# Moving the second chunk's keys and maximum, the first falls, the output weights' load and the head moments in a recurrent layer with an FP4 feed-forward

**Profiler page.** How to read it: one execution, slowest core, us unless ns; L and a number is a source line. 1 busy time by engine, 2 the same in 40 slices (tenths; PEclk the granted TensorE clock), 3 DMA queues, 4 the chain that set the end, 5 groups by cost and what they waited for, 6 DMA issues and landing times.

```text
span 905.7 us, 10973 instructions; the slowest of 8 cores (890.9 to 905.7 us)
## 1 busy us (share of the span) xinstructions
PE 697.6 (77%) x3266; PEld 321.7 (36%) x3266; DVE 768.2 (85%) x608; ACT 593.6 (66%) x526; POOL 312.8 (35%) x279
## 2 busy tenths in 40 slices
PE   0000276999998229999999999999995985499997
PEld 0000032444443005844444444444442432144443
DVE  5999995899999999799999999999999996664533
ACT  6996975888888635877777787777775733612111
POOL 4752022555554301134434444444435410111210
PEclk9999997999999659999999999999998997699999
DMA  9995335743333699866868787778679799999992
GB/s 213 193 261 127 96 96 108 118 71 35 35 35 106 172 208 241 192 145 153 211 157 219 155 200 165 183 188 203 160 159 247 193 209 281 265 204 293 322 298 88
DMA packets 215739, 158.65 MB, mean 175 GB/s; under 512 B 179824, under 2 KB 180592, under 8 KB 215680
## 3 DMA queue, kind: packets, MB, share of 16 engines
q1 hardware_dynamic: 178736, 110.39, 52.8%
q0 software_dynamic: 34640, 36.80, 18.6%
q10 hardware_dynamic: 2304, 10.75, 3.9%
HBM read 92.37 MB, written 36.70 MB: 143 GB/s over the span
## 4 chain that ended last, share of the span: by engine, by line
DVE 41%; issue 20%; PE 17%; DMA 9%; ACT 5%; SPq 4%; POOL 3%; DVEq 1%; ACTq 0%; POOLq 0%
DVE QO L1296 10%; PE P L1333 10%; DVE AM L1274 10%; DVE RA L1286 4%; PE P L609 3%; DMA woS<-woT 3%; DVE GA L767 3%; PE P L1144 3%; SPq L1045 3%; DMA wdT<-QO 2%; DVE RH L755 2%; DVE am L456 2%; DVE WS L782 2%; DVE kmax L378 2%; POOL DK L582 2%
## 5 line engine op out<-in xcount | busy, mean ns | idle before, releaser
L1160 PE MATMUL P<-wT,xqT 128*128 128x512 bf16 (+1 forms) x1536 | 307.7, 362 | 14.6 <-ACT sE L1206 12.4
L1160 PEld LDWEIGHTS P<-wT,xqT 128*128 128x128 bf16 x1536 | 150.1, 98 | 171.7 <-issue 20.9
L1333 PE MATMUL P<-wdT,hqT 128*128 128x512 bf16 x704 | 158.5, 388 | 27.6 <-ACT FS L1257 12.6
L1182 ACT ACTIVATE XB<-XB,big 128x2048 f32<-128x2048 uint16 (+2 forms) x56 | 110.7, 1977 | 72.0 <-DVE XB L1288 47.4
L609 PE MATMUL P<-mix_k,wk 128*128 128x512 bf16 x256 | 59.0, 390 | 108.2 <-DVE mix_k L495 107.6
L1274 DVE TENSOR_REDUCE AM<-XB 128x128 f32<-128x2048 f32 (+2 forms) x56 | 125.6, 2242 | 13.2 <-DMA XB<-wd 12.4
L1296 DVE SCALAR_TENSOR_TENSOR QO<-QU,SA 128x2048 bf16<-128x2048 bf16 (+2 forms) x56 | 127.5, 2276 | 9.9 <-ACT QU L1187 9.9
L1288 DVE SCALAR_TENSOR_TENSOR XB<-XB,RA 128x2048 f32<-128x2048 f32 (+2 forms) x56 | 126.2, 2254 | 5.8
L1187 ACT ACTIVATE QU<-XB,nbig 128x2048 uint16<-128x2048 f32 (+2 forms) x56 | 110.6, 1975 | 8.4 <-DVE QO L1296 0.4
L1099 POOL TENSOR_TENSOR XB<-GS,sE 128x768 f32<-128x768 f32 x44 | 80.8, 1836 | 100.9 <-DVE QO L1296 100.8
L1333 PEld LDWEIGHTS P<-wdT,hqT 128*128 128x128 bf16 x704 | 69.8, 100 | 116.1 <-issue 37.5
(11 more groups left out here) (115 smaller groups left out, 867.3 us busy)
## 6 DMA issues: line engine op xcount, KB each, us to landing
XB<-wg SPq DMA_DIRECT2D x22, 512.0 KB, 4.6
XB<-wu SPq DMA_DIRECT2D x22, 512.0 KB, 4.7
hqT_d<-HT POOLq DMA_DIRECT2D x44, 256.0 KB, 3.1
xt<-x SPq DMA_DIRECT2D x16, 512.0 KB, 8.3
s_d<-sR POOLq DMA_DIRECT2D x16, 512.0 KB, 6.2
XB<-wd SPq DMA_DIRECT2D x16, 512.0 KB, 5.0
xL<-x SPq DMA_DIRECT2D x32, 256.0 KB, 8.0
sL<-s_d POOLq DMA_DIRECT2D x32, 256.0 KB, 7.4
```

The costliest lines, as they stand in the source:

```text
L1160: last = pe.matmul(ps[:, 1024 * g + w * a:1024 * g + w * (a + 1)], xqT[:, D * (ti + a) + 128 * j:D * (ti + a) + 128 * (j + 1)], wT[n % 3][ ...
L1182: act.activation(XB[q % NXB][:, 0:NW[q]], XB[q % NXB][:, :].bitcast(U16)[:, 1:2 * NW[q]:2], AF.Identity, bias=big[:, 0:1], scale=UP).then_ ...
L1333: last = pe.matmul(bank(k), hqT[i][:, 128 * n:128 * (n + 1)], wdT[:, D * n + HF * q:D * n + HF * (q + 1)], start=(n == 0), stop=(n == NNC ...
```

**Timings so far.**

| what | value |
|---|---|
| median of 3 runs | 910.98 us (909.04 to 915.19) |
| the profiled execution | 907.05 us; span of its slowest core, core 1, 905.7 us |
| spans of the 8 cores | 890.9 to 905.7 us |
| VectorE (DVE) busy | 768.2 us, 85% of the span |
| TensorE (PE) busy | 697.6 us, 77% |
| ScalarE (ACT) busy | 593.6 us, 66% |
| GpSimd (POOL) busy | 312.8 us, 35% |
| three mix additions on VectorE with GpSimd idle, from 115.24 us | 3.50 us |
| distance of the scans of one chunk to those of the next, from 191.10 us on | 21.6 us |
| distance of the quantising jobs on VectorE, 376 to 670 us | 8.19 us |
| transfer share, core 1: 166 to 296 us; 316 to 345; 345 to 376; 676 to 811 | 0.45; 0.93; 0.99; 0.99 |
| load of the output weights, from 306.96 us | 27.88 us |

**Task.**

```python
xn = layernorm(x)                                  # no gain or bias
def mix(t): return xn * t + shift(xn) * (1 - t)    # shift: previous row
r, k, v = mix(tr) @ W_r.T, mix(tk) @ W_k.T, mix(tv) @ W_v.T
def step((a, b), (kt, vt)):                        # scan over the 2048 rows, w = -exp(decay)
    wk = kt + u; p = maximum(b, wk)
    out = (exp(b-p)*a + exp(wk-p)*vt) / (exp(b-p) + exp(wk-p) + 1e-8)
    p2 = maximum(b + w, kt); e1 = exp(b+w-p2); e2 = exp(kt-p2)
    return (e1*a + e2*vt, p2 + log(e1 + e2 + 1e-8)), out
rwkv = sigmoid(r) * outs
s = normalise_per_head(rwkv, over rows and the 64 of the head) @ W_o.T
def q(t): fp4 quantise and dequantise in blocks of 16, scale = max|block| / 6
def ffn(t): h = silu(q(t) @ q(w_gate).T) * (q(t) @ q(w_up).T); return q(h) @ q(w_down).T
out = x + s * silu(ffn(xn))                        # w_gate, w_up: 2816 x 1024
```

**Patch.**

- `keys(1)` is issued ahead of `values(0, 1)`; the second chunk's maximum is taken on VectorE after the 22nd mix instead of between the first two scans; the clamps of the first chunk stand one mix earlier on ScalarE, and those of the second chunk ahead of `betas(0)`.
- The two falls of the first chunk are made by VectorE, after the 19th mix, and no longer by GpSimd.
- The load of the output weights is issued by GpSimd at the last chunk once its keys are made, not after all chunks. It writes the same place in the memory (the first half of the mixes for the keys).
- The reciprocal is parted from `scaled`; on VectorE the head moments come ahead of the first scaling, and the second job's maxima and scales behind the normalisation of the heads.

```diff
@@ -190,4 +190,8 @@
     xqs = sb("xqs", [128, D], BF16)
 
+    nc.sbuf_base = base_m
+    woT = sb("woS", [128, NCh * D], BF16)
+    base_xb = nc.sbuf_base
+
     XW = S + OFF
     nc.sbuf_base = base0
@@ -267,4 +271,5 @@
     NH = 2 * NCh
 
+    wo_in = sem("wo_in")
     gst_ready = sem("gst_ready")
     heads_summed = sem("heads_summed")
@@ -355,6 +360,5 @@
             if m < NCh:
                 act.wait_ge(diff_ready, m + 1)
-            if m == 2 * NCh + 5:
-                act.wait_ge(edge_set2, 1)
+            if m == 2 * NCh + 4:
                 clamped(0)
                 clamped(1)
@@ -382,4 +386,11 @@
 
 
+    def fall_of_first(h):
+        lo = HS * h
+        if h == 0:
+            vec.wait_ge(edge_set2, 1)
+        vec.wait_ge(y_ready, h + 1)
+        vec.tensor_sub(DK[h][:, :], KY[:, lo:lo + HS], KY[:, lo + 1:lo + 1 + HS]).then_inc(fall_ready, 1)
+
     def head_sums():
         vec.wait_ge(rw_squared, NH)
@@ -549,4 +560,9 @@
             if m == 2 * NCh - 1:
                 maxima(0)
+            if m == 2 * NCh + 2:
+                fall_of_first(0)
+                fall_of_first(1)
+            if m == 2 * NCh + 5:
+                maxima(1)
 
     def load_w(c, ws="kvr"):
@@ -576,8 +592,5 @@
             lo = HS * (n % 2)
             pool.wait_ge(y_ready, n + 1)
-            if n == 0:
-                pool.wait_ge(edge_set2, 1)
-            if n >= 2:
-                pool.wait_ge(sum_ready, n - 1)
+            pool.wait_ge(sum_ready, n - 1)
             pool.tensor_tensor(DK[n % 2][:, :], KY[:, lo:lo + HS], KY[:, lo + 1:lo + 1 + HS],
                                OP.subtract).then_inc(fall_ready, 1)
@@ -590,6 +603,11 @@
         for c in range(NCh):
             n = 2 * c
-            fall(n)
-            fall(n + 1)
+            if c == NCh - 1:
+                pool.wait_ge(k_done, NH)
+                pool.dma_start(woT[:, :].rearrange("p (c d) -> p c d", c=NCh),
+                               woT_h.ap().rearrange("(c p) d -> p c d", p=128)).then_inc(wo_in, 16)
+            if c >= 1:
+                fall(n)
+                fall(n + 1)
             if c + 2 < NCh:
                 pool.wait_ge(k_done, n + 2)
@@ -644,6 +662,6 @@
         keys(0)
         values(0, 0)
-        values(0, 1)
         keys(1)
+        values(0, 1)
         receptances(0)
         receptances(1)
@@ -702,7 +720,7 @@
         falls(0)
         falls(1)
-        betas(0)
         clamped(2)
         clamped(3)
+        betas(0)
         opened(0)
         betas(1)
@@ -797,5 +815,4 @@
 
         rho_scan(0)
-        maxima(1)
         rho_scan(1)
         factor(0)
@@ -840,7 +857,5 @@
     wdT = sb("wdT", [128, NNC * D], BF16)
     NXB = 3
-    nc.sbuf_base = base_m
-    woT = sb("woS", [128, NCh * D], BF16)
-    base_xb = nc.sbuf_base
+    nc.sbuf_base = base_xb
     XB = [sb(f"XB{b}", [128, 2048]) for b in range(NXB)]
     end_xb = nc.sbuf_base
@@ -914,5 +929,4 @@
             eng.wait_ge(q_out[i % 3], outs(i))
 
-    wo_in = sem("wo_in")
     s_done = sem("s_done")
     s_moved = sem("s_moved")
@@ -1079,8 +1093,4 @@
 
     def pool_G():
-        pool.wait_ge(k_done, NH)
-        pool.dma_start(woT[:, :].rearrange("p (c d) -> p c d", c=NCh),
-                       woT_h.ap().rearrange("(c p) d -> p c d", p=128)).then_inc(wo_in, 16)
-
         def s_stores(k):
             for a in range(2):
@@ -1281,8 +1291,11 @@
                               OP.max).then_inc(scale_ready, 1)
 
-        def scaled(q):
+        def inverses(q):
             nb = NW[q] // 16
             vec.wait_ge(scale_ready, q + 1)
             vec.reciprocal(RA[q % 2][:, 0:nb], SA[q % 2][:, 0:nb]).then_inc(rinv_ready, 1)
+
+        def scaled(q):
+            nb = NW[q] // 16
             vec.wait_ge(rinv_ready, q + 1)
             vec.scalar_tensor_tensor(blocks(XB[q % NXB], 0, nb), blocks(XB[q % NXB], 0, nb), P63,
@@ -1300,11 +1313,13 @@
         scales(0)
         head_sums()
-        scaled(0)
+        inverses(0)
         head_moments()
-        maxima(1)
-        scales(1)
+        scaled(0)
         head_scales()
         for c in range(NCh):
             normed(c)
+        maxima(1)
+        scales(1)
+        inverses(1)
         scaled(1)
         products(0)
@@ -1312,4 +1327,5 @@
             maxima(q)
             scales(q)
+            inverses(q)
             scaled(q)
             products(q - 1)
```

More of the change, by code:

```diff
@@ L645, in pe_S @@
         values(0, 0)
+        keys(1)
         values(0, 1)
-        keys(1)
         receptances(0)
@@ L1301, in vec_G @@
         head_sums()
+        inverses(0)
+        head_moments()
         scaled(0)
-        head_moments()
-        maxima(1)
-        scales(1)
         head_scales()
```

**After the run.** Faster: a run takes 1.1% less time than it did.

| | before | after |
|---|---|---|
| median of 13 runs | 910.19 us (902.12 to 920.42) | 906.98 us (893.91 to 938.31) |
| the profiled execution | 907.05 us | 898.63 us |
| span of its slowest core | 905.7 us | 897.4 us (core 2) |
| median of its 8 core spans | 896.8 us | 889.7 us |

The ratio of the compared runs is 0.989, with a 95% interval of 0.9849 to 0.9931: 10.0 us less than 910.19 us (6.3 to 13.7). Executions in which the cores of one die were granted a lower TensorE clock are left out of the ratios, but not of the medians, which is why the medians differ by only 3.2 us; five of six executions of the changed kernel in the last experiment were such, and its ratio of 1.0163 can't be used.

The account below looks back on a forecast made before the run. VectorE's idle stretches in the recurrence and second transition were taken to matter: 4.8 + 5.1 = 9.9 us on the slowest core, 4.8 + 3.2 = 8.0 on one such as core 0; from 910.98 to 901.2 us, range 894 to 908.

Parts of the forecast that it names:

- The recurrence: Start of the recurrence: earlier maximum and clamps let TensorE begin the receptances and the gated product 4.8 us earlier.
- the shift is carried through the chunks: Chunks after the recurrence: every chunk moves by the same 4.8 us, as the repeating chunk pattern is unchanged.
- The second transition: Output weights loaded at the last chunk are there in time; VectorE's wait for the rounding goes, keeping 3.2 to 5.1 us.
- the fifth rounding would be ready in time: Second transition: first gate product ends at about 353 us, so VectorE works without a gap through the quantisation.
- The order of the head moments: Moving the head moments and the first scaling only trades places on VectorE: 0.
- The tail: End of the kernel, transfers nearly saturated: should merely start earlier.
- The other side: Early 4 MB weight load and the tail's saturated transfers give back everything and 3 us more: 914 us; chance of slower 0.04.
- the second term: The second transition's share of the sum: 5.1 us on the slowest core, 3.2 on a core such as core 0.

Follow-up runs that it names:

- the last experiment: The changed kernel again, beside the early load alone and the recurrence alone on one chip; changed kernel's ratio 1.0163, not usable, its profiled execution 900.07 us.
- the recurrence part alone: Changed kernel's keys, maximum, clamps and falls, with output weights' load and head-moment order as in the kernel before; ratios 0.9987 and 0.9946 of the kernel before.

**Why the prediction was right, with one step over-stated.**

**Main cause.** The kernel became 1.1% faster (ratio 0.989, 0.9849 to 0.9931, 10.0 us) because VectorE, the engine that bounds it, reaches its long run of quantising jobs earlier, by two independent gains. First, the second chunk's maximum amid the mixes lets the clamps free the accumulator before the mixes end: the second chunk's first scan stands 42.7 us behind the first maximum instead of 47.7. Second, the output weights arrive before the normed heads, so that the projections start 8.2 us behind the first quantising job instead of 18.5 and the first gate product 36.4 instead of 41.1; this shortens the first to the eighth job from 66.1 to 63.8 us in one execution and 62.4 in another. Each of the two distances moved alone when its part was made alone. In the times, the early load alone took the kernel to 0.9931 of before (0.9879 to 0.9983); the recurrence part alone to 0.9987 and 0.9946 in two comparisons, whose intervals both hold no change, so that its gain is shown by the traces and not by the times.

**The recurrence, forecast 4.8 us: right, in size and in mechanism.** The forecast was that an earlier maximum lets the clamps free the accumulator, so that TensorE starts the receptances as soon as the mixes end. The forecast had the mixes end 1.9 us later and the receptances start 4.8 us earlier. The traces show 1.5 us later (19.2 instead of 17.7 us behind the first maximum) and 4.9 us earlier. With the maximum alone put back the receptances went 3.3 us later. With the falls put back on GpSimd, three mixes took 6.90 us again instead of 3.50, and the receptances came 1.1 us later: so the two falls, 2.35 us together on the busiest engine, cost less than they did on the idle one. The Trainium skill, page "GPSIMD Engine Reference", section "1. Specifications", says that GpSimd shares its SBUF interfaces with VectorE and contends with VectorE instructions that have two SBUF inputs. The mixes are such instructions, and the trace agrees: 3.50 against 6.90 us.

**That the shift is carried through the chunks: right.** From that scan to the first quantising job it is 150.2 us before and 150.3 after, and from job 8 to job 45 303.2 and 302.9 us.

**The second transition, forecast 3.2 to 5.1 us: the mechanism right, the size too large.** Core by core the forecast took away the whole wait of VectorE for the rounding. It measured 2.3 us in the pair of traces. The step that failed is the one that said that the fifth rounding would be ready in time. I had the first gate product end, and so the first silu start, at about 353 us; on core 2 the product began at 348.74, held 3.80 us by the transposed weights. It then ran at a granted clock of 0.71 in the mean, so that it took 9.96 us where as many products took 7.27 before, and ScalarE loaded the table for the silu only at 358.75. A wait of VectorE of 1.73 us stayed (0.4 to 3.2 us over the cores). So the term of 3.2 to 5.1 us missed two things: the wait for the transposed weights, and the slow clock behind it. With the first silus issued behind the roundings the wait of VectorE vanished on all cores and the eight jobs took 62.2 us, which shows that the silu ahead of the fifth rounding is what passes the delay on. The most that the early load could give is 66.1 less 62.2, 3.9 us; alone it gave 3.6.

**The order of the head moments, forecast 0: right within what an execution varies by, while the weights are early.** Undoing it gave 62.2 us for the eight jobs, the changed kernel 62.4 and 63.8. The projections do start 2.7 us earlier by it, but the first gate product waits for the transposed weights either way (it starts 35.7 to 36.4 us behind the first job), so no gain comes of it. There is even a small price that the forecast of 0 left out. TensorE, done with the projections earlier, waits longer ahead of the gate product (3.1 to 5.7 us instead of 1.4 to 3.8), and then its granted clock falls: on all eight cores in both traces of the changed kernel, on one of eight with the old order. The gate product needs 8.9 to 9.8 us up to the silu's table load instead of 8.0. With the weights late and the new order, the transition took 68.8 us against 66.0 to 66.4 with the old one. That is from one execution, and what lengthens it stays open; ScalarE's waits for the stores of the projected rows, 7.0 us on core 0 against 5.2 before, do not explain it, as over the eight cores they are no longer than before (2.8 against 3.5 us in the median).

**The tail, forecast merely to start earlier: right.** From job 45 to the end it is 206.9 us before and 207.5 after in the median, but 203 to 217 us from core to core, and in both traces the slowest core is the one with the longest tail (216.6 us before, 215.8 after). That spread is wider than either gain.

**The other side**, that early transfers would stall VectorE and give all back, did not happen: the transfer share of 316 to 345 us fell. It was 0.93 before; the table by stretches of core 2 after (length, busy time and number of PE, PEld, DVE, ACT and POOL, granted clock, transfer share, GB/s):

```profile
316.00:345.00 29.00, 22.80 (x95) 9.23 (x96) 27.64 (x29) 14.79 (x11) 1.15 (x2) 0.87 0.49 147
345.00:376.00 31.00, 27.26 (x225) 23.40 (x226) 28.22 (x18) 23.64 (x18) 4.68 (x6) 0.89 0.98 239
```

**How near the total came is partly luck.** The forecast took 9.8 us off, and the ratio says 10.0 (6.3 to 13.7). But in the traces the second term measured 2.3 us and not 3.2 to 5.1, and all distances together give 7.0 us. What the times don't settle is how the 10 us divide: the traces give 5.0 us to the recurrence and 2.3 to 3.9 us to the weights, while the timed ratios lean to the weights, inside intervals of half a per cent.

**What to carry to other kernels.**

When another engine waits for a shared accumulator and the bounding one later waits for it in turn, look for the small instruction that frees the accumulator (here a maximum of 2.3 us) and place it before the long work that doesn't need the accumulator, even on the busiest engine. When a wait is taken away, price the next one in the queue: the gate product was ready for its projections, but not for its transposed weights, and the silu ahead of the rounding passed that delay on. TensorE's slow start behind that wait (9.96 us for what took 7.27) belongs to its price. A light operation on an idle engine is not free when it slows the bounding one (three mixes took 6.90 us instead of 3.50); and a transfer moved to a stretch at half load can shorten a large one in the crowded stretch (the quantised rows took 20.8 us instead of 32.7).

**What the runs showed of the hardware.**

- **The same gated product took 1.4 or 2.9 us beside GpSimd.** Two cores of the execution with the falls on GpSimd, 155 to 164 us; core 1, then core 2:

```profile
157.82 3.73 POOL L595 TENSOR_TENSOR DK<-KY 128x1024 f32<-128x1024 f32 x2
159.74 2.90 DVE L812 SCALAR_TENSOR_TENSOR nrm<-GA,LW 128x1024 bf16<-128x1024 f32 x1 [7.25 <-ACT LW L707]
```

```profile
158.00 4.72 POOL L595 TENSOR_TENSOR DK<-KY 128x1024 f32<-128x1024 f32 x2
159.62 1.36 DVE L812 SCALAR_TENSOR_TENSOR nrm<-GA,LW 128x1024 bf16<-128x1024 f32 x1 [6.99 <-ACT LW L707]
```

  Either VectorE is slow and GpSimd's two falls take 3.73 us, or VectorE is quick and they take 4.72. In the kernel before all cores had the second form (1.35 to 1.37 us). The product came 1.92 us behind the start of the falls in the first pair and 1.62 us in the second, and the second fall starts about 1.85 us behind the first. So it matters which of the product and the second fall starts first. In seven traces compared for it, of all eight cores, each product that started between the two falls took 1.2 to 1.7 us, and the second fall 2.9 us instead of 1.9. Each that started within 0.01 us of a fall, or up to 0.8 us behind one, took 2.2 to 3.0 us, the less the later it came, and that fall its 1.9. This moves the second chunk's first scan by about 1.5 us from core to core and from execution to execution. Five cores had the slow form with the silus behind the roundings, where the scan came 1 us late though that change acts far behind it, and five with the maximum put back, where it is part of the scan's 4.5 us.
- **The loads took longer side by side.** In the median of the cores the load of the output weights took 27.4 us when issued about 4 us behind that of the quantised rows (before), and 24.0 us when issued about 17 us ahead of it (after, 20.2 to 25.7); that of the rows (4 MB) took 32.7 and 20.8 us.
- **A shorter wait of TensorE did not spare its slow start.** The wait ahead of the receptances fell from 9.35 to 5.0 us, yet from the first receptance product to the next values it took 16.2 us before and 16.0 after, in the median of the cores. The granted clock of TensorE on core 2 after, in two stretches (length, busy time and number, clock, transfer share, GB/s):

```profile
139.00:143.00 4.00, 3.14 (x8) 0.57 0.28 88
143.00:147.00 4.00, 4.00 (x20) 1.00 0.47 128
```

  The first stretch is mostly at the lower level, 1.2 GHz, with 8 products, the second at 2.4 GHz with 20. The first gate product shows the same behind its wait of 3.80 us: a clock of 0.71 over its 9.96 us, and 1.00 before the change, when it had no wait. The Trainium skill, page "TensorE: Matmul & The Clock Gate", section "What's actually happening", has 1.2 GHz as the clock after idleness and 2.4 GHz as the busy one; the rows agree.
